# Two-layer cross attention: both halves of the value product in one block with the maxima's transposes, and a unit's output steps in other slots

## What was changed

The constants move the late key projections from slot 5 to slot 7 and the value projections from slot 3 to slot 2. On TensorE, the second half of a unit's value product, done in phase t of unit t - 3, is now preceded directly by the first half, which was done one phase earlier (as unit t - 2) behind slot 6; the maxima's transposes stand right in front of both. The transposes of the output go from behind slot 4 of phase t (unit t - 3) to behind slot 0 of the next one, the transposes of the normalised output from behind slot 6 to behind slot 3 of the next one, the output projection from behind slot 0 of phase t to behind slot 6 of the same, and the query projections two slots later. ScalarE, VectorE and GpSimd do their parts of these steps in slots that match.

```diff
--- before.py
+++ after.py
@@ -42,7 +42,7 @@
 X_LOADS = (((0, 2), 1), ((2, 5), 2), ((5, 8), 4), ((8, 12), 6), ((12, 16), 9))
 ROWS_PHASE, W_O_PHASE, LATER_W_PHASE = 0, 2, 9
 
-K_SLOT, V_SLOT = 5, 3
+K_SLOT, V_SLOT = 7, 2
 KV_PLAN = {t: ((2 * t + 3, 2, 2), (2 * t + 4, 5, 5)) for t in range(3)}
 K_PLAN = {(t, slot): b for t, plan in KV_PLAN.items() for b, slot, _ in plan}
 V_PLAN = {(t, slot): b for t, plan in KV_PLAN.items() for b, _, slot in plan}
@@ -441,18 +441,18 @@
                     split_k(u)
 
             def phase(t):
+                if live(t - 1):
+                    split_max(t - 1)
                 if live(t - 5):
                     affine(t - 5)
-                if live(t - 1):
-                    split_max(t - 1)
-                if live(t - 4):
-                    inverse_deviation(t - 4)
                 if live(t - 3):
                     add_bias(t - 3)
                 if live(t + AHEAD):
                     split_q(t + AHEAD)
                 for b in keys_of(t):
                     split_k(b)
+                if live(t - 4):
+                    inverse_deviation(t - 4)
 
             head()
             for t in range(LAST_PHASE + 1):
@@ -535,12 +535,12 @@
                         exp(t - 2, kv)
                     if kv == 1 and first_layer(t - 6):
                         copy_yT(t - 6)
-                    if kv == 2 and live(t - 3):
+                    if kv == 1 and live(t - 3):
                         copy_oT(t - 3)
-                    if kv in (4, 5) and live(t + AHEAD):
-                        read_q(t + AHEAD, kv - 4, qk_bank)
-                    if kv == 6 and live(t - 3):
-                        copy_attnT(t - 3)
+                    if kv == 3 and live(t - 4):
+                        copy_attnT(t - 4)
+                    if kv in (5, 6) and live(t + AHEAD):
+                        read_q(t + AHEAD, kv - 5, qk_bank)
                     if t <= O_BANK_PHASES:
                         if (t, kv) in K_PLAN:
                             read_k(K_PLAN[t, kv], o_bank)
@@ -674,18 +674,20 @@
 
             def phase(t):
                 def slot(kv):
-                    if kv == 5 and live(t - 3):
-                        normalise(t - 3)
+                    if kv == 7 and live(t - 4):
+                        add_input(t - 4)
                     if live(t):
                         maximum(t, kv)
-                    if kv == 1 and live(t - 1):
-                        negate_max(t - 1)
-                    if kv == 1 and live(t - 4):
-                        add_input(t - 4)
-                    if kv == 2 and live(t - 4):
+                    if kv == 1:
+
+                        if live(t - 1):
+                            negate_max(t - 1)
+                        if live(t - 4):
+                            normalise(t - 4)
+                        if live(t - 5):
+                            standardise(t - 5)
+                    if kv == 7 and live(t - 4):
                         moments(t - 4)
-                    if kv == 6 and live(t - 4):
-                        standardise(t - 4)
                     if (t, kv - 1) in V_PLAN:
                         values(V_PLAN[t, kv - 1], 0)
 
@@ -892,27 +894,27 @@
                 if first_layer(t - 6):
                     transpose_y(t - 6)
                 if live(t - 4):
-                    project_out(t - 4)
+                    transpose_o(t - 4)
                 slot(1)
+
                 if live(t - 1):
                     transpose_max(t - 1)
                 if live(t - 3):
-                    probs_v(t - 3, 1)
+                    for a in range(PAIR):
+                        probs_v(t - 3, a)
                 slot(2)
+                slot(3)
+                if live(t - 4):
+                    transpose_attn(t - 4)
+                slot(4)
                 if live(t + AHEAD):
                     project_q(t + AHEAD, 0)
-                slot(3)
+                slot(5)
                 if live(t + AHEAD):
                     project_q(t + AHEAD, 1)
-                slot(4)
-                if live(t - 3):
-                    transpose_o(t - 3)
-                slot(5)
                 slot(6)
-                if live(t - 2):
-                    probs_v(t - 2, 0)
-                if live(t - 3):
-                    transpose_attn(t - 3)
+                if live(t - 4):
+                    project_out(t - 4)
                 slot(7)
 
             head()
```

## The computation

```python
def _gqa_forward(hidden_state, encoder_hidden_state, encoder_attention_mask, Wq, bq, Wk, bk, Wv, bv, Wo, bo, gamma, beta):
    q = hidden_state @ Wq + bq
    k = encoder_hidden_state @ Wk + bk
    v = encoder_hidden_state @ Wv + bv
    q = q.reshape(b, l, KVH, GROUPS, HD).transpose(0, 2, 3, 1, 4)
    k = k.reshape(b, s, KVH, HD).transpose(0, 2, 1, 3)
    v = v.reshape(b, s, KVH, HD).transpose(0, 2, 1, 3)
    scores = jnp.einsum('bkgld,bksd->bkgls', q, k) * scale
    scores = scores + encoder_attention_mask[:, :, None, :, :]
    attn = jax.nn.softmax(scores, axis=-1)
    out = jnp.einsum('bkgls,bksd->bkgld', attn, v)
    out = out.transpose(0, 3, 1, 2, 4).reshape(b, l, H)
    out = out @ Wo + bo
    x = out + hidden_state
    mu = jnp.mean(x, axis=-1, keepdims=True)
    var = jnp.var(x, axis=-1, keepdims=True)
    return (x - mu) * jax.lax.rsqrt(var + EPS) * gamma + beta
...
x = layer0(x, ctx); x = layer1(x, ctx)     # x (16, 128, 256) float32; the mask is all zeros
```

## The kernel as it stood

| | |
|---|---|
| time, median of 3 | 340.81 us (340.58 to 341.62) |
| the profiled execution: time, span | 341.28 us, 339.4 us |
| mean granted TensorE clock | 0.956 |
| TensorE matmul (PE) busy | 306.6 us (90%) |
| VectorE (DVE) busy | 249.8 us (74%) |
| GpSimd (POOL) busy | 228.6 us (67%) |
| ScalarE (ACT) busy | 215.1 us (63%) |
| chain that ended last | PE 79%, DMA 8%, POOL 3% |
| busiest matmul groups | L708 100.8 us, L728 98.0, L819 73.4, L740 38.7, L845 33.3 |
| longest vector group | L564 (row maxima) 168.3 us, 682 ns each |

### One profiled run, no edit

How to read it: one execution, slowest core, us unless ns; L and a number is a source line. 1 busy time by engine, 2 the same in 40 slices (tenths; PEclk the granted TensorE clock), 3 DMA queues, 4 the chain that set the end, 5 groups by cost and what they waited for, 6 DMA issues and landing times.

```text
span 339.4 us, 8002 instructions
## 1 busy us (share of the span) xinstructions
PE 306.6 (90%) x2720; PEld 205.4 (61%) x2720; DVE 249.8 (74%) x530; ACT 215.1 (63%) x496; POOL 228.6 (67%) x447
## 2 busy tenths in 40 slices
PE   4484849999999999999999999999999999999971
PEld 4473727666676666676666666666666666554221
DVE  6632645678877887888888888888888888887332
ACT  3112217767776777777777777777777777666650
POOL 7026553767787777868777777777777777655544
PEclk9777678999999999999999999999999999999998
DMA  6816677768454566443544444434445455420101
GB/s 179 238 52 172 175 233 192 201 164 237 127 164 126 161 180 180 120 122 74 131 115 116 112 109 109 115 100 138 130 133 133 127 133 135 127 64 18 36 16 36
DMA packets 38346, 44.40 MB, mean 131 GB/s; under 512 B 12192, under 2 KB 32288, under 8 KB 36000
## 3 DMA queue, kind: packets, MB, share of 16 engines
q1 hardware_dynamic: 35744, 42.51, 46.2%
q10 hardware_dynamic: 2560, 1.35, 1.4%
HBM read 33.10 MB, written 9.96 MB: 127 GB/s over the span
## 4 chain that ended last, share of the span: by engine, by line
PE 79%; DMA 8%; POOL 3%; issue 2%; SPq 2%; DVE 2%; ACT 2%; POOLq 0%; ACTq 0%; DVEq 0%
PE oT_bank L819 17%; PE s_bank L708 16%; PE t_bank L728 15%; PE o_bank L845 8%; PE qk_bank L740 7%; PE o_bank L831 4%; DMA q_stack<-max_parts 4%; PE o_bank L837 3%; DMA q_scratch<-q_parts 3%; PE misc_bank L803 2%; DMA xT_sb<-x_t 2%; PE misc_bank L754 1%; PE qk_bank L854 1%; PE misc_bank L747 1%; DVE row_max L564 1%
## 5 line engine op out<-in xcount | busy, mean ns | idle before, releaser
L564 DVE TENSOR_REDUCE row_max<-s_bank 128x4 f32<-128x512 f32 x256 | 168.3, 682 | 60.0 <-PE s_bank L708 59.6
L468 ACT ACTIVATE probs<-t_bank 128x512 f32<-128x512 f32 x256 | 151.0, 603 | 70.8 <-PE t_bank L728 68.9
L708 PE MATMUL s_bank<-k_stack,q_stack 72*128 72x128 bf16 x1024 | 100.8, 222 | 4.0 <-DMA k_stack<-k_scratch 2.3
L708 PEld LDWEIGHTS s_bank<-k_stack,q_stack 72*128 72x128 bf16 x1024 | 76.4, 99 | 44.7 <-DVE row_max L564 29.6
L728 PE MATMUL t_bank<-q_stack,k_stack 75*128 75x512 bf16 x256 | 98.0, 385 | 5.4 <-DMA q_stack<-max_parts 4.3
L819 PE MATMUL oT_bank<-probs,v_ones 128*32 128x512 f32 x512 | 73.4, 600 | 0.0
L359 POOL TENSOR_TENSOR q_rest<-qT,q_parts 128x256 f32<-128x256 f32 (+1 forms) x32 | 21.2, 663 | 49.0 <-ACT q_parts L481 40.3
L740 PE MATMUL qk_bank<-xT_sb,wq_sb 128*128 128x128 f32 x240 | 38.7, 287 | 0.0
L740 PEld LDWEIGHTS qk_bank<-xT_sb,wq_sb 128*128 128x128 f32 x240 | 37.6, 204 | 1.3
L845 PE MATMUL o_bank<-wo_sb,attnT 128*128 128x256 f32 x128 | 33.3, 382 | 0.7 <-ACT attnT L503 0.7
L728 PEld LDWEIGHTS t_bank<-q_stack,k_stack 75*128 75x128 bf16 x256 | 24.8, 98 | 9.7 <-DMA q_stack<-max_parts 5.0
(11 more groups left out here) (82 smaller groups left out, 368.6 us busy)
## 6 DMA issues: line engine op xcount, KB each, us to landing
q_stack<-q_scratch SPq DMA_DIRECT2D x32, 576.0 KB
q_scratch<-q_parts SPq DMA_DIRECT2D x32, 192.0 KB, 3.5
k_stack<-k_scratch SPq DMA_DIRECT2D x90, 48.0 KB
result<-x_sb SPq DMA_DIRECT2D x16, 128.0 KB, 3.9
k_scratch<-k_parts SPq DMA_DIRECT2D x16, 96.0 KB, 4.4
mask_sb<-mask ACTq DMA_DIRECT2D x2, 512.0 KB, 5.5
xT_sb<-x_t SPq DMA_DIRECT2D x2, 512.0 KB, 5.2
cT_sb<-c_t SPq DMA_DIRECT2D x2, 512.0 KB, 4.8
```

Of the source, the lines that this page charges most:

```text
L468: nc.scalar.activation(probs[:, u % 2, kv], t_bank[kv % 2][:], ACT.Exp).then_inc(exp_done, 1)
L564: nc.vector.tensor_reduce(row_max[:, u % 2, GROUP * kv:GROUP * (kv + 1)], s_bank[kv % 2][:].rearrange("p (g s) -> p g s", g=GROUP), AX.X, ...
L708: mm = nc.tensor.matmul(s_bank[kv % 2][:, g * S:(g + 1) * S], q_stack[0:TERM_ROWS, r, GROUP * kv + g], k_stack[0:TERM_ROWS, r, kv], start= ...
```

## A guess before measuring

The prediction took TensorE to bound the steady phases; 340.8 us less 8 us for the dropped block edges plus 3 us for waits in key-split phases gave 335.8 us, range 332.0 to 341.0 us.

## On the chip

Change in run time: -0.78%.

| | before | after |
|---|---|---|
| time, median | 340.81 us (340.54 to 342.09, 10 runs) | 338.24 us (336.80 to 340.62, 10 runs) |
| ratio, 95% interval | | 0.9922 (0.9893 to 0.9950) |
| profiled execution: time, span | 341.28 us, 339.4 us | 337.82 us, 335.9 us |
| a steady phase of the first layer | 8.64 us | 8.43 us |

The kernel is 0.8% faster, by 2.6 us in the medians and 3.5 us between the two profiled spans. The single executions of the changed kernel spread over 3.8 us, those of the kernel before over 1.6 us here and over 2.1 and 2.3 us in the seven executions that went with each round of experiments.

What follows compares the result with a forecast made beforehand.

Steps and rivals of the forecast that it cites:

- The edge at 0.25 us per phase, 8 us in all: On TensorE, joining both value-product halves in one block drops one block edge per phase: 0.09 + 0.16 = 0.25 us, times 32.
- All other matmuls only move.: On TensorE, the matmuls outside the joined block change place only; no gain or loss was put on them.
- The side chain in plain phases: VectorE and GpSimd end the maxima's split some 0.6 us later; about 0.3 us of slack before TensorE's transposed scores, which holds.
- the way to the other side: Late deviation and split make VectorE and the maxima's load hold TensorE up 0.5 us in all 32 phases: 348.8 us; slower 0.14.
- The phases with a key split, 3 us back: In seven phases the deviation waits behind GpSimd's key split, standardising holds up VectorE, TensorE waits about 0.5 us each.
- The tail gains nothing: At the end of the run, the tail stays a chain of the same steps, with no gain.

## Afterwards

### Why the prediction was right in direction and short in size

The prediction was 335.8 us, in a range of 332.0 to 341.0 us; the kernel took 338.24 us against 340.81 us. The gain was put at 5 us and is 2.6 us. Below, a phase is one round of the pipeline of eight slots, one slot per key/value head, and a block is a run of matmuls on 32-column strips.

**The main cause.** The gain is the edge of one block per phase: what it costs to enter, fill and leave it. Both halves of the value product and the maxima's transposes now hold TensorE for 2.07 us, where the two blocks took 1.21 + 1.00 us, the second started 0.09 us late, and the transposes behind it took 0.05 us more. That is 0.28 us; 0.07 us of it goes into a new wait for a maximum, and a steady phase falls from 8.64 to 8.43 us. With the halves apart in the new slots, and VectorE relieved by maxima over half of the keys, the phase stayed 0.26 us over that of the change. The Trainium skill, TensorEngine Tiling (Array Packing), Key Properties, says that a change of the tiling mode drains TensorE; the traces agree in so far as it takes 0.31 us instead of 0.22 us into such a block.

**The edge at 0.25 us per phase, 8 us in all.** The mechanism was right, and the edge by itself was 0.28 us. What a steady phase gains is 0.21 us, which makes 5.7 us over the 27 phases between unit 4 and unit 31. These phases gained 7.05 us; the other 1.4 us lie mainly in the last four, which gained 0.50 us each, and the prediction did not have them. That the sum came near 8 us is in part luck.

**"All other matmuls only move."** This step missed, though it cost the forecast nothing. The moves are what makes the merge a gain. With the merge alone, in the old slots, a phase took 9.16 us and the kernel 354.3 us; with the moved slots alone 9.14 us and 358.0 us; with both 8.43 us and 338.2 us. VectorE is the reason. A maximum takes it over 0.6 us, while two slots with nothing between them want one every 0.44 us, so it must be given its other work while TensorE is in the long block. In the whole change the reciprocal, the division and the standardising lie there and it idles 0.39 us. With the merge alone it idles 1.40 us in the block and then holds TensorE up three times per phase, 0.80 us, and 8.64 - 0.28 + 0.80 is the 9.16 us measured. With the moved slots alone, halving the maxima's work took 0.45 us off the phase. With the query projections put back between the earlier slots a phase took 0.45 us more than with the change (346.8 us in all), for the same want of filler between later slots, a part of it through ScalarE. Which of the moved steps the gain needs, apart from the queries, was not tested one by one.

**The side chain in plain phases: tighter, but it holds.** This came out, with one misreading. The prediction said that VectorE now takes maximum 1 before it negates the maxima; it does so in both kernels. The split ended 3.62 us ahead of the first transposed scores instead of 4.17 us, 0.55 us later where 0.6 us was forecast. The negation starts 0.79 us behind the start of the maxima's transposes instead of 0.50 us, behind maxima that are still waiting, and GpSimd now has the deviation ahead of the split. TensorE did not wait for the load in any steady phase, so the way to the other side, 0.5 us lost in all 32 phases, did not come about.

**The phases with a key split, 3 us back.** This step missed. The deviation did come late behind the split of a key (in the phase at 135 us VectorE waited 0.94 us for it), but TensorE did not wait: the value projection, now behind slot 2, gave it 0.45 us of work just there. Three phases in that part of the run, two of them with a key, took 27.04 us instead of 27.98 us: 0.31 us gained in each.

**The tail gains nothing.** This step missed too. The end from the last transposed scores on grew from 13.5 to 15.8 us. The whole last value product, 1.90 us, now stands behind the last exponential, and the transposes of the last unit wait in the shared bank for the projection and the residual of the unit before, 2.65 us behind the value product instead of 0.67. With the last unit's transposes in two free banks its projection came 1.9 us earlier and the end 1.0 us. The other 1.3 us were not tested; half a value product and two sets of transposes that used to be done ahead of the last transposed scores (1.00, 0.49 and 0.27 us) now stand behind them.

**The start was left out.** TensorE waits 1.88 us instead of 0.43 us for the load of unit 2's maxima: the load is 0.39 us later, and TensorE arrives 1.06 us earlier, since steps that stood ahead of this point were moved behind it. Behind the wait the granted clock falls to the lower level, which costs about 1.5 us (an estimate: 4.80 us for steps that take 3.27 us in a steady phase). Up to unit 4 the change is 1.0 us behind, with some 2.1 us of work less done. Putting the queries back let GpSimd finish the maxima's split 0.58 us earlier, but the load ended 0.41 us later than in the change and the clock fell all the same. What would spare the fall stays open, as does what makes single executions differ by 3.8 us.

In the profiled execution the start and the end give back 3.55 us of the gain, where the key splits were to give back 3 us. That the sum came out in the range is in part luck: one wrong loss stood in for two others.

### What to carry to other kernels

Blocks in another array shape are worth joining, but price the join by what the other engines do meanwhile: a longer block needs work for the engine that empties the banks, moved into it, and the matmuls that leave other places were its breathing space there. Look at each part of such a change as if it were alone; here each alone loses 4 to 5% and both together gain 0.8%. And count the first and the last units of a pipeline separately. A step that was moved a phase later is missing at the start, where TensorE then comes early to a load and waits, and at the end it meets its neighbour's shared bank with nothing left to cover it.

### What the runs showed of the hardware

- The fall of the granted clock does not follow the length of the wait ahead of it in a simple way. Behind a wait of 1.88 us near 67 us it was at a mean of 0.64 for 4 us; behind one of 1.32 us (queries put back) at 0.64 and then 0.51 for another 4 us; behind one of 1.60 us (moved slots alone) and one of 0.59 us (merge alone) it stayed at 1.00. What decides it was not found.
- Matmuls on 32-column strips that write two different banks run on within one block with no start of their own in the rows: six transposes and sixteen value matmuls took 2.07 us, the six with eight 1.21 us, so that the second eight cost 0.86 us against 1.00 us in a block of their own.
